# A layer of attention and experts: where ScalarE issues the loads of rows and takes one root

### What is the reference?

```python
xn = layernorm(x)                                  # (8, 512, 256)
q, k, v = xn @ Wq.T, xn @ Wk.T, xn @ Wv.T           # 16 heads of 16
k = k / max(norm(k), 1e-12);  k_bar = mean(k)
gamma = sigmoid(W_gamma * k_bar + b_gamma)
lam = sigmoid(W_lambda * k_bar + b_lambda)
rho = (1 - lam) * gamma
S = rho * S + (1 - rho) * outer(v, k);  y = q @ S   # scan over 512 steps
attn = y @ Wo.T
ffn = shared_ffn(xn) + sum over the top 2 of 8 experts of weight * expert_ffn(xn)
# each ffn: gelu(xn @ w1.T + b1) @ w2.T + b2, 256 -> 1024 -> 256
out = x + attn + ffn
```

### What was edited?

The function that loads a unit's rows is defined earlier. The loads of units 0 and 1 are issued in batch j = B - 3 = 5, the sixth, of the first phase. The load of unit i+2 is issued ahead of unit i's activations. The root of the norms stands behind `turned(0)`.

```diff
+            def load_unit(i):
+                wait(act, xT_ps, i - 1)
+                act.wait_ge(xn_stored[(i // 2) % 2], 16 * (i // 4 + 1))
+                act.dma_start(xg[i % 2][:, :, :], xs_tiles[:, 2 * i:2 * i + 2, :]).then_inc(xg_in[i % 2], 16)
+
             for j in range(B):
...
                 if j + 3 < B:
                     std_of(j + 3)
+                if j == B - 3:
+                    load_unit(0)
+                    load_unit(1)
                 if j + 1 < B:
                     rows_high(j + 1)
...
-            def load_unit(i):
-                wait(act, xT_ps, i - 1)
-                act.wait_ge(xn_stored[(i // 2) % 2], 16 * (i // 4 + 1))
-                act.dma_start(xg[i % 2][:, :, :], xs_tiles[:, 2 * i:2 * i + 2, :]).then_inc(xg_in[i % 2], 16)
...
+            turned(0)
             act.wait_ge(n2_ready, 1)
             act.wait_ge(rec_stored[0], 16 * (B // 2))
             act.activation(nrm, n2, ACT.Sqrt).then_inc(nrm_ready, 1)
-            load_unit(0)
-            load_unit(1)
-            turned(0)
             for i in range(NU):
...
                 if t is not None:
                     features(t)
+                if i + 2 < NS:
+                    load_unit(i + 2)
                 gelu(i)
                 if i + 1 < NU:
                     turned(i + 1)
                 gelu_high(i)
-                if i + 2 < NS:
-                    load_unit(i + 2)
```

### Where does the old version spend its time?

One profiled execution on the slowest core, in us unless ns is written; L12 is line 12 of the kernel. 1 busy time (PEld: TensorE's weight loads), 2 busy tenths in 40 slices (PEclk: granted clock), 3 DMA queues, 4 the chain that ended last, 5 costly groups with the idle time before them and its releaser, 6 DMA issues.

```text
span 1041.0 us, 20984 instructions
## 1 busy us (share of the span) xinstructions
PE 885.5 (85%) x8292; PEld 849.0 (82%) x8292; DVE 660.1 (63%) x989; ACT 446.2 (43%) x879; POOL 551.3 (53%) x520
## 2 busy tenths in 40 slices
PE   2889689651169998999979879999999999999995
PEld 2778589651169998999979769989999999999995
DVE  6554276420035554898958859988888898894331
ACT  4666465310034454443425325344454444444451
POOL 5456554077740011678586377675666465474433
PEclk9999889875579999999989989999999999999998
DMA  9999948560034466769867857686776864673410
GB/s 317 171 366 382 364 177 227 188 100 3 1 85 173 174 216 243 295 189 318 287 215 250 275 162 258 186 259 210 254 243 158 276 180 133 179 206 104 62 29 1
DMA packets 92239, 205.99 MB, mean 198 GB/s; under 512 B 23840, under 2 KB 55088, under 8 KB 87984
## 3 DMA queue, kind: packets, MB, share of 16 engines
q0 software_dynamic: 32304, 64.14, 24.7%
q1 hardware_dynamic: 45120, 81.00, 24.2%
q10 hardware_dynamic: 14720, 59.52, 15.3%
HBM read 136.57 MB, written 78.26 MB: 206 GB/s over the span
## 4 chain that ended last, share of the span: by engine, by line
PE 65%; DMA 11%; issue 10%; POOL 6%; DVE 5%; ACT 2%; ACTq 0%; POOLq 0%; DVEq 0%; SPq 0%
PE ps_low L655 11%; PE ps_low L656 10%; PE ps_low L657 10%; PE ps_o L759 8%; PE ps_o L761 8%; PE ps_o L760 8%; DMA xg<-xs 4%; PE ps_y L797 3%; DMA out<-res 2%; POOL out L430 2%; DMA b1f<-b 2%; PE ps_x L715 2%; POOL xg L397 1%; PE ps_s L805 1%; DVE mem L1103 1%
## 5 line engine op out<-in xcount | busy, mean ns | idle before, releaser
L593 ACT ACTIVATE g_sb<-ps_low,b1f 128x256 f32<-128x256 f32 x440 | 183.0, 471 | 259.6 <-PE ps_low L657 172.5
L759 PE MATMUL ps_o<-wf,g_hi 128*128 128x256 f32 x880 | 254.2, 289 | 16.4 <-issue 15.6
L760 PE MATMUL ps_o<-wf,g_hi 128*128 128x256 f32 x880 | 249.0, 283 | 17.7 <-issue 17.7
L655 PE MATMUL ps_low<-xT_hi,wf 128*128 128x256 f32 x880 | 253.1, 288 | 12.8 <-DMA b1f<-b 5.6
L761 PE MATMUL ps_o<-wf,g_lo 128*128 128x256 f32 x880 | 249.0, 283 | 12.8 <-issue 12.8
L656 PE MATMUL ps_low<-xT_lo,wf 128*128 128x256 f32 x880 | 249.1, 283 | 6.8 <-issue 6.8
L430 POOL DMA_INDIRECT out<-yb,meta_all x78 | 148.2, 1900 | 198.3 <-DVE yb L1075 114.0
L657 PE MATMUL ps_low<-xT_hi,wf 128*128 128x256 f32 x880 | 249.2, 283 | 3.0 <-issue 3.0
L759 PEld LDWEIGHTS ps_o<-wf,g_hi 128*128 128x128 f32 x880 | 168.0, 191 | 20.1 <-issue 14.9
L655 PEld LDWEIGHTS ps_low<-xT_hi,wf 128*128 128x128 f32 x880 | 169.1, 192 | 18.3 <-issue 8.2
L760 PEld LDWEIGHTS ps_o<-wf,g_hi 128*128 128x128 f32 x880 | 167.8, 191 | 18.3 <-issue 18.3
(11 more groups left out here) (180 smaller groups left out, 1370.4 us busy)
## 6 DMA issues: line engine op xcount, KB each, us to landing
wf<-wsp SPq DMA_DIRECT2D x64, 512.0 KB
mem<-decay_d ACTq DMA_DIRECT2D x32, 1024.0 KB, 5.4
rec<-rec_d ACTq DMA_DIRECT2D x32, 640.0 KB, 7.6
wsp<-hl POOLq DMA_DIRECT2D x39, 512.0 KB
rec_d<-mem SPq DMA_DIRECT2D x8, 2048.0 KB, 9.4
wsp<-mem SPq DMA_DIRECT2D x25, 512.0 KB
raw<-w_all POOLq DMA_DIRECT2D x47, 256.0 KB
mem<-w_all SPq DMA_DIRECT2D x25, 256.0 KB
```

What stands on the lines that cost most here:

```text
L593: act.activation(g_sb[:, j, :], low[:, j // 2, (j % 2) * U:(j % 2 + 1) * U], ACT.Gelu_apprx_tanh, bias=b1f[:, j:j + 1]).then_inc(gelu_done, 1)
L655: pe.matmul(dst, lh, rh, start=(k == 0), stop=False)
L759: pe.matmul(dst, g_hi[p][:, j, own], wh, start=(j == 0 and m == 0), stop=False)
L760: pe.matmul(dst, g_hi[p][:, j, own], wl, start=False, stop=False)
```

### How long did it take before?

| what | value |
|---|---|
| time, median of 3 runs | 1040.25 us (1027.22 to 1042.12) |
| the profiled execution's own time | 1043.28 us |
| its span in the profile | 1041.0 us |
| mean granted TensorE clock | 0.933 |
| TensorE matmuls busy | 885.5 us (85%) |
| VectorE busy | 660.1 us (63%) |
| GpSimd busy | 551.3 us (53%) |
| ScalarE busy | 446.2 us (43%) |

### What did the forecast say?

Around the change the kernel goes at TensorE's pace: 18.0 us of waits - 1 for gates + 3 for clock = 20 us, less 1 for DMA, takes 19 us off 1040.25, about 1021 us, range 1005 to 1034.

### What happened to the run time?

The kernel now needs 1.8% less time.

| | median of n runs | lowest to highest | ratio to before, 95% interval |
|---|---|---|---|
| before | 1037.15 us (10) | 1027.22 to 1043.33 | |
| after | 1017.91 us (10) | 1007.17 to 1023.71 | 0.9817 [0.9766, 0.9867] |

The change made the kernel faster by about 19 us, 1.8%. The profiled execution of the changed kernel took 1022.5 us, with a span of 1020.3 us against 1041.0 us. The same kernel varies by 16 us from run to run, so the times say how much was won and the traces say where.

A forecast was written before the change was run, and what follows sets the result against it.

The forecast's parts named there:

- The first wait goes whole (9.5 us): At the handover TensorE's 9.5 us wait for rows goes whole, with the first two loads issued about 30 us earlier.
- The later loads go out some 9 us sooner, which covers 7 and 1.5 us: Later loads, issued ahead of eight activations, roughly 9 us earlier, cover TensorE's second wait (7 us) and third (1.5 us).
- The cause of the long landings: Loads for the turns at 192.95 and 207.75 took 17.70 and 13.42 us where DMA engines were 80% busy.
- 3 us fewer at half clock: TensorE's clock was granted at 0.83 around its idle stretches; with them gone, an estimated 3 us fewer at half clock.
- The gates hold unit 1's low part about 1 us: VectorE's gates, which hang on the root, follow closer behind and may hold unit 1's low part about 1 us.
- What DMA still holds, 1 us: 1 us taken off the 20 us sum for what DMA still holds.
- The starved stretch keeps its length and moves forward with the units: GpSimd's 64 scatters, about 80 us from 207.3, starve TensorE; this starts after unit 4's rows are placed, so moves forward.
- The feared growth: The starved stretch catches TensorE at a worse point and grows by a third, 27 us, giving 1048 us.

### Why was the prediction right, and where it was off?

The change issues the loads of rows earlier on ScalarE, those of units 0 and 1 (256 rows each) in the first phase and each later one ahead of a unit's activations. The prediction was 1021 us, from 19 us won. Measured were 1017.91 us, ratio 0.9817 [0.9766, 0.9867], 19 us won. The main cause is that TensorE no longer waits for rows: three waits before unit 7, together 18.0 us, went away, and what lies behind them did not grow. It was shown by parts. The two early loads alone gave 0.9901, the later loads ahead alone gave 0.9887, and their product, 0.979, is the gain of both within the intervals. Distances between units are taken below between the starts of their low parts on VectorE, behind which TensorE's first layer begins.

- **The first wait goes whole (9.5 us).** Right. Unit 0's load went out at 95.4 us in place of 121.7 us. The way from the last copy of the first phase to unit 0's low part fell from 10.66 to 1.59 us, 9.07 us. With only the later loads moved ahead, a wait of 10.3 us stood there again.
- **The later loads go out some 9 us sooner, which covers 7 and 1.5 us.** Right. Unit 5's load was issued 0.42 us ahead of unit 4's low part before and 11.48 us ahead of it after, so 11 us sooner. The way from unit 4 to unit 6 fell from 33.44 to 23.46 us. It was 23.45 to 23.46 us in each trace with these loads ahead, and 35.40 us in the trace with only the early loads changed.
- **The cause of the long landings.** The prediction named the busy DMA engines in that stretch. They were busy with a 4 MB copy of x to the output. With that copy moved behind the scatters and the loads left behind the casts, the same way took 23.45 us too. A longer lead and less traffic cure the same wait: the load that took 17.70 us beside the copy landed in under 11 us without it (issued at 176.30, turned at 187.05). The Trainium skill, "DMA: Bandwidth & Descriptors", section "Queues, rings and completion order", has each DMA engine go round between the queues that have work, packet by packet. The trace agrees in that the copy, on GpSimd's queue, lengthened a load on ScalarE's queue by some 7 us or more.
- **3 us fewer at half clock.** Right where the waits were, and partly lost elsewhere. Unit 0 to unit 1 fell from 10.81 to 9.58 us, and unit 4 to unit 6 gave 9.98 us where the waits were 8.5 us: 2.7 us together. TensorE's busy time for the same work fell by 1.2 and 1.4 us there, with the granted clock up from 0.68 to 0.82 and from 0.90 to 1.00. But from unit 1 to unit 4 its busy time rose by 1.6 us (32.21 to 33.78 us, granted clock 1.00 to 0.95), so that in these two traces only 1 us was left of the 3. In the kernel before, the first-layer matmuls of unit 0 started 0.21 us apart at first and 0.12 us apart later. The Trainium skill, "TensorE: Matmul & The Clock Gate", section "Part 1: The HAM clock gate", has the two levels as 1.2 and 2.4 GHz, idle and busy; the trace agrees with granted clocks of 0.5 and 1.0 of full speed.
- **The gates hold unit 1's low part about 1 us.** Too small, and in part elsewhere. From unit 1 to unit 4 the changed kernel lost 2.6 us (33.88 to 36.45 us). TensorE's wait for the decay scales rose from 0.9 to 1.9 us, and the 1.6 us at half clock stand behind it. The four other traces with the early loads took 34.2 to 34.8 us there, three of them at a granted clock of 1.00, so only 0.3 to 0.9 us of the loss is sure to be the change's.
- **What DMA still holds, 1 us.** This term missed a new wait. A load that goes out earlier can go out into worse traffic: unit 7's was issued at 180.94 us inside the copy, was 35.36 us on its way, and TensorE stood 12.9 us at its turn. With a third buffer, or with the copy moved, that wait vanished, and only 5.2 and 2.0 us of the time from the first scatter to unit 8 came back. So by these traces most of the wait cost nothing. It lay inside the time of the scatters, and the stretch ended with them: in all the traces TensorE ran freely again 8 to 9 us behind the last scatter, with or without that wait.
- **The starved stretch keeps its length and moves forward with the units.** Right in kind. This is the time in which GpSimd issues 64 scatters and TensorE is hardly served, 2.97 us busy of 20. The first scatter moved from 207.31 to 192.78 us, and from it to unit 8's low part 102.6 us passed before and 98.3 us after. The feared growth did not come; in all the traces with any part of the change or with the copy moved it was 93 to 98 us. The stretch ended 9.1 us behind the last scatter in both kernels; from there unit 8's low part came 13.1 us later before and 7.5 us later after. Before, unit 7's rows were turned one matmul at a time inside the starved stretch; in the changed kernel they were turned ahead of it, so TensorE had less left to do. Counted from unit 6's low part this is 2.9 us more than the prediction had: a small part of the gain comes from where the scatters caught TensorE.

That the sum met the 19 us so closely is in part luck. Between the two traces 17.7 us were won up to unit 6, net of 1.7 us by which this execution's first phase was longer. Another 2.9 us up to unit 8, and 1.9 us behind it for which no cause was found, were not in the prediction's sum.

The root's move behind unit 0's turned rows is a small part: with the root in front and all else as changed, the way from unit 0's turn to its low part was 4.1 us in place of 2.4 us, and the kernel's time, 1021.81 us, could not be told from the changed kernel's.

### What carries over to other kernels?

Where a load stands in an engine's program sets when it goes out: issue it as soon as its buffer is free, ahead of the work that does not need it. Price such a move by the waits that end on the load, and then look at what traffic the earlier issue runs into, since a big copy on another queue can hold up a small load, here 17.70 us beside the copy and under 11 us without it. Before counting a wait as lost time, see whether a stretch behind it ends by something else, as here by the scatters: 12.9 us of wait taken away gave 5.2 and 2.0 us.

### What did the runs show of the hardware that was not expected?

- While GpSimd issued 64 indirect scatters (some 1.27 us apart), TensorE started a matmul only every 1.4 to 3.5 us, mostly every 2.8 us, although the profile names nothing that it waited for. This holds in the kernel before and in every other trace, from 10 us behind the first scatter, or later, to 8 or 9 us behind the last one. In the changed kernel, after its wait of 12.9 us, TensorE ran 7 us without a gap before it slowed. No run here tells why. The chain of waits of the kernel with a third buffer shows it, with the four matmuls of one turn 2.1 to 3.5 us apart (start us, us, what), where they take 0.44 us together elsewhere:

```profile
259.23 0.37 PE ps_x L718
262.03 0.37 PE ps_x L718
265.53 0.37 PE ps_x L718
267.64 0.37 PE ps_x L718
```

- A load of 256 KB landed in 2.6 us when it was issued at 141.3 us in the kernel before, took 17.70 us there beside the 4 MB copy, and took 35.36 us in the changed kernel beside the copy and then SyncE's weight loads.
- The first phase, whose DMA engines were 93 to 104% busy from 100 to 120 us, ended between 120.28 and 129.69 us in eight executions, one of each kernel, with nearly the same program up to there. Some half of the 16 us by which the times of one kernel spread can lie there; each kernel was traced once, so this was not shown.
